# Three-stage transformer block on eight cores: query and value units of the attention in other slots, squares on ScalarE, query weights ahead of reciprocals

## The chip, the cores and the metric

One Trainium2 chip, eight cores. Each core runs the same program on its own 2048 rows of the sequence, with a halo ahead of them. The metric is the device time in microseconds of the slowest core; lower is better.

## The reference

The input is x of shape (4, 4096, 1024). Three residual layers follow one another:

```python
x = x + 0.5 * ffn(layernorm(x))
x = x + attention(layernorm(x))
x = x + 0.5 * ffn(layernorm(x))

# ffn, with x_prev = x shifted by one row
xr = mu_r * x + (1 - mu_r) * x_prev
xk = mu_k * x + (1 - mu_k) * x_prev
r = sigmoid(xr @ W_r.T)
out = r * (square(relu(xk @ W_k.T)) @ W_v.T)

# attention: 16 heads of 64, rotary position in q and k, each row sees 128 rows to both sides
qkv = x @ Wqkv + bias
probs = softmax(q @ k.T / 8 + mask)
out = (probs @ v) @ Wo + bias
```

## The kernel before

A core holds 18 tiles of 128 rows (two of them halo), taken as nine pairs p = 0 to 8. All weights lie in SBUF as f16. There are three stages: A (first feed-forward), B (attention) and C (second feed-forward). The order of the work on every engine is written out by hand; semaphores tie the engines together. Each unit of matmuls fills one of the eight PSUM banks, which `psum_plan` hands out in the order of the units.

*Stage A.* The first three pairs are interleaved in an opening (`opening`, and the same order written out in each engine's program). From pair 3 on a pair takes four key units, four receptance units and four value units on TensorE (`ffn_pair`). ScalarE evacuates the keys with a relu (`relu`), VectorE squares them in place (`square`), and the value units wait for all four squares. For each pair VectorE also does the statistics of the next rows (`stats`, `stats2`), mixes neighbouring rows for the next pair (`mix_d`, `mix_k`, `mix_r`) and multiplies and adds the gates (`gates`). `mix_d` of pair 3 waits for the receptance unit (1, 1, 1), since it overwrites what that reads. GpSimd turns variances into reciprocals (`rstd`, `rstd2`; ScalarE's normalisation waits for them) and issues the weight loads, the six halves of the attention's weights among them, by `load_q(i)`, one a pair: i = 4 and 5 are the halves of the query weights `wqq`. These loads convert f32 to f16.

*Stage B.* The work is laid out in rounds of eight slots. `b_units(p, s)` says which units of matmuls stand in slot s of round p: K (keys, two units of 256 columns twice), Q (queries), V (values, two units of 512 columns), W (output projection, in slots 1 and 5). From slot (1, 4) on each slot also has the scores of one group of four heads (`group`, `scores`), in PSUM banks 0 to 3, between its two units; from three slots later the weighted sum of an earlier group (`summed`, `weighted`). A group goes through VectorE (`maxima`), ScalarE (`exps`, which empties the bank), VectorE again (`window`, a multiplication by the mask in SBUF), a transposing DMA of `P` into `PT`, TensorE (`weighted`) and a normalisation. K and Q units are evacuated by ScalarE (`evac_qk`) into `raw`, and rotated in three operations by GpSimd (`rope`; for pair 0 and the keys of pair 1 by VectorE); `evac_qk` of a query waits for the rotation of the key with the same number. In rounds 3 to 5 the slots 1 and 5 also hold the statistics (`stats3`) for stage C's early rows. The attention's input comes from DRAM by transposing loads (`load_l2`, tile `l2f`), two for a pair.

*Stage C* is like A; its first pairs are interleaved with the last rounds of B. Its last unit is the value unit (8, 1, 1): 512 columns, gated by VectorE in two passes and stored.

## Time and profile before

| what | value |
|---|---|
| median of 3 runs | 717.03 us |
| lowest and highest | 714.13 and 719.99 us |
| profiled execution | 717.43 us |
| its span, slowest core | 715.8 us |
| spans of the eight cores | 707.4 to 715.8 us |
| busy share TensorE, VectorE, ScalarE, GpSimd | 94%, 80%, 51%, 42% |

The span runs from the first to the last instruction of the slowest core, here core 2. The profiled execution's own time is 1.6 us longer than this span. Times in the rows are microseconds from a core's start; in a timeline row the first number is the start, the second the duration, and brackets give the idle time before it and what ended it. A name like `psum<-l2f,wqq` reads: psum is written from l2f and wqq.

### The profile page before, as it was taken

The numbers are of one execution on the slowest core, as the hardware profiler recorded it, in microseconds if no ns is written. First come the engines' busy times: TensorE is split into PE (matmuls) and PEld (weight loads), VectorE is DVE, ScalarE is ACT, GpSimd is POOL, SyncE is SP. The second block draws the span as 40 slices with busy tenths as digits, with TensorE's granted clock in tenths as the row PEclk, the third lists the DMA queues.
The fourth block names the chain that finished last, engine by engine and source line by source line (L and its number), as shares of the span: only waits on it lengthen the run. The fifth ranks groups of instructions, "written<-read, shape, count | busy, mean of one in ns | idle before, by whom it ended". The sixth has DMA issues, their size and how long they took to land.

```text
span 715.8 us, 15330 instructions; the slowest of 8 cores (707.4 to 715.8 us)
## 1 busy us (share of the span) xinstructions
PE 676.0 (94%) x5634; PEld 415.9 (58%) x5634; DVE 574.1 (80%) x1182; ACT 368.6 (51%) x716; POOL 299.6 (42%) x362
## 2 busy tenths in 40 slices
PE   0899999999997999999999999999998999999997
PEld 0764555565456665657565657574753655566663
DVE  4875988898877688888888888888998777777873
ACT  3643344414435686677777767666863313333321
POOL 4310233303311197979798888797610000111100
PEclk9999999999998999999999999999999999999999
DMA  8999799988799469989898979897999844444221
GB/s 185 151 184 169 221 202 219 211 166 160 141 186 169 74 134 177 193 175 200 173 198 166 205 158 185 165 187 155 221 227 160 210 154 109 128 147 122 100 74 59
DMA packets 207529, 118.55 MB, mean 166 GB/s; under 512 B 175168, under 2 KB 190144, under 8 KB 207456
## 3 DMA queue, kind: packets, MB, share of 16 engines
q1 hardware_dynamic: 191280, 102.64, 62.9%
q0 software_dynamic: 16176, 14.94, 16.3%
q8 instruction: 45, 0.74, 0.5%
q14 instruction: 28, 0.23, 0.1%
HBM read 57.01 MB, written 32.77 MB: 125 GB/s over the span
## 4 chain that ended last, share of the span: by engine, by line
PE 44%; DVE 19%; DMA 13%; issue 9%; ACT 7%; POOL 6%; SPq 1%; DVEq 0%; POOLq 0%; ACTq 0%
PE psum L1247 9%; PE psum L1219 9%; PE psum L1266 7%; PE psum L1297 7%; ACT P L747 6%; PE psum L1287 5%; DMA PT<-P 5%; DMA wk<-wk 3%; DVE psum L967 3%; PE psum L1309 3%; DMA wqq<-wqkv 3%; DMA lnfa<-lta 2%; DVE P L1087 2%; DVE nmx L1079 2%; PE psum L1345 2%
## 5 line engine op out<-in xcount | busy, mean ns | idle before, releaser
L747 ACT ACTIVATE P<-psum,nmx 128x384 bf16<-128x384 f32 x272 | 136.0, 586 | 88.0 <-DVE nmx L1079 68.7
L290 POOL TENSOR_SCALAR mv<-mv 128x1 f32<-128x1 f32 x53 | 13.8, 261 | 313.1 <-DVE mv L866 235.3
L1079 DVE TENSOR_REDUCE nmx<-psum 128x2 f32<-128x768 f32 x136 | 123.0, 944 | 4.2 <-PE psum L1345 3.8
L351 POOL TENSOR_TENSOR rt<-raw,cosr 128x512 f16<-128x512 f16 x60 | 73.9, 1232 | 48.2 <-ACT raw L698 41.0
L1087 DVE TENSOR_TENSOR P<-P,masks 128x1024 bf16<-128x1024 bf16 x68 | 68.2, 1003 | 26.2 <-ACT P L747 26.0
L355 POOL TENSOR_TENSOR rt<-raw,sinr 128x512 f16<-128x512 f16 x60 | 77.2, 1287 | 0.0
L1219 PE MATMUL psum<-xka,wk 128*128 128x256 f16 (+1 forms) x576 | 63.6, 274 | 5.2 <-DMA wk<-wk 5.2
L1297 PE MATMUL psum<-l2f,wqq 128*128 128x256 f16 (+1 forms) x576 | 63.0, 263 | 4.5 <-DMA wqq<-wqkv 4.5
L698 ACT ACTIVATE raw<-psum,qkb_sb 128x256 f16<-128x256 f32 (+2 forms) x144 | 58.4, 484 | 16.8 <-PE psum L1297 15.8
L1297 PE MATMUL psum<-l2f,wqk 128*128 128x256 f16 (+1 forms) x576 | 66.8, 272 | 0.0
L1309 PE MATMUL psum<-wo,atfm 128*128 128x512 f16 x272 | 64.4, 380 | 0.9 <-DMA atfm<-attm 0.9
L1287 PE MATMUL psum<-wqv,l2f 128*128 128x512 f16 x272 | 64.2, 380 | 0.0
L1219 PEld LDWEIGHTS psum<-xka,wk 128*128 128x128 f16 x576 | 56.1, 101 | 13.0 <-DVE xka L926 4.7
L1266 PE MATMUL psum<-wv,kfa 128*128 128x512 f16 x272 | 60.1, 379 | 3.1 <-DVE kfa L947 3.1
L1247 PE MATMUL psum<-wr,xra 128*128 128x512 f16 x272 | 60.0, 379 | 0.0
L1266 PE MATMUL psum<-wv,kfc 128*128 128x512 f16 x256 | 58.4, 385 | 1.6 <-DVE xc L969 1.6
L1219 PE MATMUL psum<-xkc,wk 128*128 128x256 f16 x512 | 58.1, 273 | 1.0 <-DVE xc L969 1.0
L1297 PEld LDWEIGHTS psum<-l2f,wqk 128*128 128x128 f16 x576 | 52.9, 99 | 10.1 <-issue 3.8
L1297 PEld LDWEIGHTS psum<-l2f,wqq 128*128 128x128 f16 x576 | 49.6, 98 | 13.9 <-issue 7.9
L1247 PE MATMUL psum<-wr,xrc 128*128 128x512 f16 x256 | 57.1, 379 | 0.5 <-DVE xrc L941 0.5
L666 ACT ACTIVATE kfc<-psum 128x512 f16<-128x512 f32 x32 | 18.5, 594 | 70.7 <-PE psum L1219 70.7
L1219 PEld LDWEIGHTS psum<-xkc,wk 128*128 128x128 f16 x512 | 49.6, 98 | 9.0 <-DVE xc L969 1.3
(122 smaller groups left out, 1039.6 us busy)
## 6 DMA issues: line engine op xcount, KB each, us to landing
xa<-x SPq DMA_DIRECT2D x17, 512.0 KB, 11.0
x<-xa SPq DMA_DIRECT2D x17, 512.0 KB, 6.7
xp<-x SPq DMA_DIRECT2D x17, 512.0 KB, 4.3
x<-xp SPq DMA_DIRECT2D x17, 512.0 KB, 3.3
xc<-x SPq DMA_DIRECT2D x16, 512.0 KB, 4.6
out<-xc SPq DMA_DIRECT2D x15, 512.0 KB, 2.8
ln<-l2t SPq DMA_DIRECT2D x18, 256.0 KB, 7.8
wk<-wk POOLq DMA_DIRECT2D x4, 512.0 KB, 23.3
```

The lines of the kernel that those rows point to most:

```text
L351: g.tensor_tensor(AP(rt[0], ofs, tok(1)), AP(src, ofs, tok(1)), AP(cosr, ofs, [[256, 128], [0, 2], [1, 128 * n]]), ALU.mult)._wait_ge(*emp ...
L355: g.tensor_tensor(AP(rt[1], ofs, tok(1)), AP(src, 256 + ofs, [[512, 128], [-256, 2], [1, 128 * n]]), AP(sinr, ofs, [[512, 128], [256, 2], ...
L698: last = a.activation(raw[u][:, b, lo:256], bank(key)[:, 256 * b + lo:256 * (b + 1)], AF.Identity, bias=qkb[:, c:c + 1], scale=1.0 if kind ...
L747: a.activation(P[n % 2][:, 384 * j:384 * (j + 1)], pb[j][:, 0:384], AF.Exp, bias=nmx[:, i:i + 1])._wait_ge(S["rowmax"], 2 * n + j // 2 + 1 ...
L1079: v.tensor_reduce(nmx[:, 4 * (n % 2) + 2 * b:4 * (n % 2) + 2 * b + 2], AP(psum, 1024 * b, [[4096, 128], [512, 2], [1, 384]]), AX.X, ALU.ma ...
L1087: v.tensor_tensor(edges, edges, AP(mask, 256 * kind, [[768, 128], [0, 4], [128, 2], [1, 128]]), ALU.mult)._wait_ge(*emptied(("S", r, g, 3) ...
L1219: last = t.matmul(ps[:, 256 * j + lo:256 * (j + 1)], wk[:, c, 128 * (2 * u + j):128 * (2 * u + j + 1)], bufs[st]["xk"][place(st, p)][:, c, ...
L1247: last = t.matmul(ps[:, :], bufs[st]["xr"][place(st, p)][:, c, 128 * i:128 * (i + 1)], wr[:, c, 512 * h:512 * (h + 1)], start=(c == 0), st ...
L1266: last = t.matmul(ps[:, :], bufs[st]["kfm"][place(st, p)][:, c, 128 * i:128 * (i + 1)], wv[:, c, 512 * h:512 * (h + 1)], start=(c == 0), s ...
L1287: last = t.matmul(ps[:, :], ln2fm[p % 2][:, c, 128 * u:128 * (u + 1)], wqv[:, c, 512 * key[3]:512 * (key[3] + 1)], start=(c == 0), stop=(c ...
L1297: last = t.matmul(ps[:, 256 * b + lo:256 * (b + 1)], w[:, c, 128 * ch:128 * (ch + 1)], ln2fm[p % 2][:, c, lo:256], start=(c == 0), stop=(c ...
L1309: mm = t.matmul(ps[:, :], attn_fm[r % 2][:, c, :], wo[:, c, 512 * h:512 * (h + 1)], start=(c == 0), stop=False)
```

## The change

1. In a round, Q units stand in slots 4 and 6 (before: 6 and 7), and the second tile's V unit in slot 7 (before: 4). In the first rounds the V units that stood in slots (1, 4), (1, 5) and (2, 1) stand in (1, 3), (1, 5) and (1, 7). GpSimd's rotations follow the same order.
2. From pair 3 of stage A on, `square` is done by ScalarE, behind each two relus, and no longer by VectorE.
3. In the opening, the receptance units of the second column half are done for pair 1 before pair 0.
4. `load_q(5)` is issued at the start of the last pass of GpSimd's loop in stage A, ahead of the reciprocals of tiles 14 and 15.
5. Stage C's rows 2 and 3 are loaded in slot (9, 0), not (8, 6); the attention input of round 3 at slot (2, 1), not (2, 2).
6. The last value unit of stage C is split in two of 256 columns in two banks, with a gate and a store each.

```diff
-MOVED = {(0, 4): [], (1, 3): [], (1, 4): [("V", 0, 1, 0), ("V", 0, 1, 1)], (1, 5): [("V", 1, 0, 0), ("V", 1, 0, 1)],
-         (2, 1): [("V", 1, 1, 0), ("V", 1, 1, 1)]}
+MOVED = {(0, 7): [], (1, 3): [("V", 0, 1, 0), ("V", 0, 1, 1)], (1, 5): [("V", 1, 0, 0), ("V", 1, 0, 1)],
+         (1, 7): [("V", 1, 1, 0), ("V", 1, 1, 1)]}
@@ b_units
-        if s in (0, 2, 6, 7):
-            kind, u = ("K", s) if s < 4 else ("Q", 2 * (s - 6))
+        if s in (0, 2, 4, 6):
+            kind, u = ("K", s) if s < 4 else ("Q", s - 4)
-        if s in (3, 4):
-            return [("V", p, s - 3, h) for h in range(2) if (p, s, h) != (0, 3, 0)]
+        if s in (3, 7):
+            return [("V", p, s // 4, h) for h in range(2) if (p, s, h) != (0, 3, 0)]
@@ gpsimd_program
+            if p == LAST:
+                load_q(5)
             for t in range(2):
                 rstd2(2 * p - 2 + t)
...
-            load_q(p - 3)
+            if p < LAST:
+                load_q(p - 3)
...
-        for key in b_units(1, 6) + b_units(1, 7):
+        for key in b_units(1, 4) + b_units(1, 6):
...
-            for s in (0, 2, 6, 7):
+            for s in (0, 2, 4, 6):
@@ sync_program
-                if p < 4:
-                    y.wait_ge(*full(("V", p - 2, 1, 1)))
+                y.wait_ge(*full(("V", p - 2, 1, 1)))
...
-                if 1 <= p < LAST and s in ({1: 5, 2: 2}.get(p, 1), 6):
+                if 1 <= p < LAST and s in ({1: 5}.get(p, 1), 6):
...
-                if p == 8 and s == 6:
+                if p == 9 and s == 0:
                     for r in (2, 3):
                         load_c(r)
...
-        for h in range(2):
-            store_out(17, h)
+        store_out(17, 0)
+        for q in range(2):
+            y.wait_ge(*emptied(REST if q else FINAL))
+            y.dma_start(out_d[15 * 128:16 * 128, 512 + 256 * q:768 + 256 * q], x_at("c", 17)[:, 512 + 256 * q:768 + 256 * q]
+                        ).then_inc(S[f"so{XC[8] + 1}"], 16)
@@ scalar_program and vector_program, opening (the same for tensor_program)
-            for p in range(3):
+            for p in (0, 1, 2) if h == 0 else (1, 0, 2):
@@ scalar_program, stage A, pairs 3 to 8
             relu("a", p, 0)
             relu("a", p, 1)
+            square("a", p, 0)
+            square("a", p, 1)
...
             relu("a", p, 2)
             relu("a", p, 3)
+            square("a", p, 2)
+            square("a", p, 3)
@@ vector_program, stage A, pairs 3 to 8
-            square("a", p, 0)
             if p < LAST:
                 stats("a", 2 * p + 2)
                 stats("a", 2 * p + 3)
-            square("a", p, 1)
             stats2(2 * p - 2)
             stats2(2 * p - 1)
-            square("a", p, 2)
-            square("a", p, 3)
@@ vector_program, gate
+            if key == FINAL:
+                for q, which in enumerate((key, REST)):
+                    part, xq = bank(which)[:, 0:256], x_at(st, 17)[:, 512 + 256 * q:768 + 256 * q]
+                    step(v.scalar_tensor_tensor(part, bufs[st]["r_sb"][place(st, p)][:, 1, 512 + 256 * q:768 + 256 * q], 1.0,
+                                                part, ALU.add, ALU.mult)._wait_ge(*full(which)))
+                    v.tensor_tensor(xq, part, xq, ALU.add)._wait_ge(S["dve"], own[0]
+                                                                   ).then_inc(evac_sem(which), 1)
+                return
@@ tensor_program, values
+            if key == FINAL:
+                for q, part in enumerate((key, REST)):
+                    for c in range(8):
+                        last = t.matmul(bank(part)[:, 0:256], bufs[st]["kfm"][place(st, p)][:, c, 128 * i:128 * (i + 1)],
+                                        wv[:, c, 768 - 256 * (1 - q):1024 - 256 * (1 - q)], start=(c == 0), stop=(c == 7))
```

TensorE at the start of the scores, before. `l2f,wqk` are keys (x64: all of pair 1), `wqv,l2f` half a tile of values, `l2f,wqq` queries, `kT,qT` the scores of a group:

```order
L1297 MATMUL psum<-l2f_107,wqk 128x256 x64
L1287 MATMUL psum<-wqv,l2f_106 128x512 x8
L1345 MATMUL psum<-kT,qT 128x128 x24
L1287 MATMUL psum<-wqv,l2f_106 128x512 x8
L1287 MATMUL psum<-wqv,l2f_107 128x512 x8
L1345 MATMUL psum<-kT,qT 128x128 x24
L1287 MATMUL psum<-wqv,l2f_107 128x512 x8
L1297 MATMUL psum<-l2f_107,wqq 128x256 x16
L1345 MATMUL psum<-kT,qT 128x128 x24
```

And the same place now:

```order
L1321 MATMUL psum<-l2f_107,wqk 128x256 x64
L1311 MATMUL psum<-wqv,l2f_106 128x512 x16
L1321 MATMUL psum<-l2f_107,wqq 128x256 x16
L1369 MATMUL psum<-kT,qT 128x128 x24
L1321 MATMUL psum<-l2f_107,wqq 128x256 x16
L1311 MATMUL psum<-wqv,l2f_107 128x512 x8
L1369 MATMUL psum<-kT,qT 128x128 x24
L1311 MATMUL psum<-wqv,l2f_107 128x512 x8
L1321 MATMUL psum<-l2f_107,wqq 128x256 x16
L1369 MATMUL psum<-kT,qT 128x128 x24
```

Both units of V(0, 1) now stand ahead of the first scores, and a query unit too.

TensorE in slots (2, 0) to (2, 2), before (`vaug,PT` is a weighted sum):

```order
L1297 MATMUL psum<-l2f_106,wqk 128x256 x16
L1363 MATMUL psum<-vaug,PT_124 128x65 x12
L1287 MATMUL psum<-wqv,l2f_107 128x512 x8
L1345 MATMUL psum<-kT,qT 128x128 x8
L1345 MATMUL psum<-kT,qT 128x256 x8
L1287 MATMUL psum<-wqv,l2f_107 128x512 x8
L1363 MATMUL psum<-vaug,PT_125 128x65 x12
L1297 MATMUL psum<-l2f_106,wqk 128x256 x16
```

And now:

```order
L1321 MATMUL psum<-l2f_106,wqk 128x256 x16
L1387 MATMUL psum<-vaug,PT_124 128x65 x12
L1369 MATMUL psum<-kT,qT 128x128 x8
L1369 MATMUL psum<-kT,qT 128x256 x8
L1387 MATMUL psum<-vaug,PT_125 128x65 x12
L1321 MATMUL psum<-l2f_106,wqk 128x256 x16
```

Slot (2, 1) has lost its two value units and holds only scores and a weighted sum.

GpSimd at the end of stage A, before:

```order
L299 DMA wqq<-wqkv 128x8x512
L290 TENSOR_SCALAR mv_131<-mv_131 128x1
L291 TENSOR_TENSOR mv_131<-mv_131,halfc 128x1
L293 TENSOR_SCALAR mv_131<-mv_131 128x1
L290 TENSOR_SCALAR mv_131<-mv_131 128x1
L291 TENSOR_TENSOR mv_131<-mv_131,halfc 128x1
L293 TENSOR_SCALAR mv_131<-mv_131 128x1
L299 DMA wqq<-wqkv 128x8x512
```

And now:

```order
L301 DMA wqq<-wqkv 128x8x512 x2
L292 TENSOR_SCALAR mv_131<-mv_131 128x1
L293 TENSOR_TENSOR mv_131<-mv_131,halfc 128x1
L295 TENSOR_SCALAR mv_131<-mv_131 128x1
L292 TENSOR_SCALAR mv_131<-mv_131 128x1
L293 TENSOR_TENSOR mv_131<-mv_131,halfc 128x1
L295 TENSOR_SCALAR mv_131<-mv_131 128x1
```

The two halves of the query weights are issued one behind the other, ahead of both reciprocals.

## Rows read from the trace of the kernel before

**Rows 1.** All cores: span and mean granted TensorE clock.

```profile
core 2: 715.8 us, clock 0.993
...
core 6: 709.9 us, clock 0.993
```

**Rows 2.** Timeline of TensorE, core 2, seam of stages A and B.

```profile
215.74 4.16 PE L1297 MATMUL psum<-l2f,wqk 128*128 128x144 f16 x64
...
225.38 1.87 PE L1297 MATMUL psum<-l2f,wqq 128*128 128x32 f16 x64 [4.49 <-DMA wqq<-wqkv]
227.09 9.01 PE L1297 MATMUL psum<-l2f,wqk 128*128 128x256 f16 x64
...
237.76 0.51 PE L1345 MATMUL psum<-kT,qT 32*128 32x128 f16 x24
```

**Rows 3.** The same timeline on core 6.

```profile
213.73 4.16 PE L1297 MATMUL psum<-l2f,wqk 128*128 128x144 f16 x64
...
220.43 7.15 PE L1297 MATMUL psum<-l2f,wqk 128*128 128x256 f16 x64
228.75 1.90 PE L1287 MATMUL psum<-wqv,l2f 128*128 128x512 f16 x8 [1.17 <-ACT raw L698]
```

**Rows 4.** Window, core 2: engines' busy us (x), granted clock, DMA share, GB/s.

```profile
226.00:228.00 2.00, 2.00 (x52) 1.75 (x49) 1.93 (x11) 1.40 (x7) 0.00 (x0) 0.50 1.04 420
```

**Rows 5.** Timeline of TensorE, core 2: scores of slots (5, 0), (6, 0), (7, 0).

```profile
364.57 0.58 PE L1345 MATMUL psum<-kT,qT 32*128 32x384 f16 x8
...
402.01 0.58 PE L1345 MATMUL psum<-kT,qT 32*128 32x384 f16 x8
...
438.01 0.51 PE L1345 MATMUL psum<-kT,qT 32*128 32x128 f16 x16
```

**Rows 6.** Stage A, core 2: groups (busy us, mean ns | idle), timelines, line L671.

```profile
L1266 PE MATMUL psum<-wv,kfa 128*128 128x512 f16 x189 | 41.8, 379 | 3.1 <-DVE kfa L947 3.1
...
158.55 0.42 DVE L947 TENSOR_TENSOR kfa<-kfa 128x512 f16<-128x512 f16 x1
...
168.03 1.23 DVE L909 TENSOR_TENSOR xra<-lnfa 128x2048 f16<-128x2048 f16 x1 [2.04 <-DMA lnfa<-lta]
...
164.38 1.06 ACT L666 ACTIVATE kfa<-psum 128x512 f16<-128x512 f32 x2
...
L671 ACT ACTIVATE kfc<-kfc x8: 629/630/630, 515.0 to 568.7; 128x512 f16<-128x512 f16 x8
```

**Rows 7.** Timeline of VectorE, core 2, opening of stage A.

```profile
61.09 1.23 DVE L909 TENSOR_TENSOR xra<-lnfa 128x2048 f16<-128x2048 f16 x1 [11.89 <-PE psum L1247]
```

**Rows 8.** Timeline of GpSimd, core 2, end of stage A.

```profile
188.96 0.96 POOL L299 DMA_DIRECT2D wqq<-wqkv  x1 [0.20 <-issue]
204.47 0.22 POOL L290 TENSOR_SCALAR mv<-mv 128x1 f32<-128x1 f32 x1 [14.55 <-DVE mv L885]
...
207.13 0.96 POOL L299 DMA_DIRECT2D wqq<-wqkv  x1
```

**Rows 9.** SyncE's timeline from 185 us, and tile l2f from 185 to 232.

```profile
191.37 11.32 SPq L439 DMA_TRANSPOSE l2f<-ln  x2
...
209.17 11.63 SPq L439 DMA_TRANSPOSE l2f<-ln  x2
...
DMA to landing us min/median/max: 14.0/15.2/16.3
```

**Rows 10.** VectorE: timeline of core 5; group of core 2, 251 to 510.

```profile
251.68 0.70 DVE L1087 TENSOR_TENSOR P<-P,masks 128x1024 bf16<-128x1024 bf16 x1
...
253.04 1.82 DVE L1079 TENSOR_REDUCE nmx<-psum 128x2 f32<-128x768 f32 x2 [0.66 <-PE psum L1345]
...
256.06 1.51 DVE L1087 TENSOR_TENSOR P<-P,masks 128x1024 bf16<-128x1024 bf16 x1 [0.48 <-ACT P L747]
...
L1087 DVE TENSOR_TENSOR P<-P,masks 128x1024 bf16<-128x1024 bf16 x56 | 58.9, 1052 | 19.1 <-ACT P L747 18.9
```

**Rows 11.** Timeline of VectorE, core 2, end of the program.

```profile
711.69 0.69 DVE L969 TENSOR_TENSOR xc<-psum,xc 128x512 f32<-128x512 f32 x1
```

More of the change, by code:

```diff
@@ L71, in opening @@
             + u[0][0][2:3] + u[1][0][:2] + u[0][0][3:] + u[1][0][2:] + u[2][0] + half(u[0][1], 0) + half(u[1][1], 0) + half(u[2][1], 0) + turned[6] + turned[7]
-            + half(u[0][1], 1) + half(u[1][1], 1) + half(u[2][1], 1)
+            + half(u[1][1], 1) + half(u[0][1], 1) + half(u[2][1], 1)
             + half(u[0][2], 0) + half(u[0][2], 1) + u[1][2] + u[2][2])
@@ L111, in psum_plan @@
                 rotate(key, every)
+    rotate(("rest",), every)
     return fill
 FILL = psum_plan()
+FINAL, REST = ("vc", LAST, 1, 1), ("rest",)
 def by_scalar(r, g):
@@ L606, in sync_program @@
         store_out(16)
-        for h in range(2):
-            store_out(17, h)
+        store_out(17, 0)
[3 more added lines that the diff above has]
+                        ).then_inc(S[f"so{XC[8] + 1}"], 16)
         for sl in range(8):
             users = [q for q in XC if XC[q] == sl - sl % 2]
-            y.wait_ge(S[f"so{sl}"], 16 * (len(users) + (1 if sl == XC[8] + 1 else 0)))
+            y.wait_ge(S[f"so{sl}"], 16 * (len(users) + (2 if sl == XC[8] + 1 else 0)))
         for i in range(8):
@@ L1238, in recept @@
             key = ("r" + st, p, i, h)
-            if st == "a" and p == 0 and i == 1 - h:
+            if st == "a" and (p, i) == (h, 1 - h):
                 t.wait_ge(S[f"gwr{h}"], 16)
@@ L1264, in values @@
             ps = open_bank(key) if opens else bank(key)
+            if key == FINAL:
[3 more added lines that the diff above has]
+                                        wv[:, c, 768 - 256 * (1 - q):1024 - 256 * (1 - q)], start=(c == 0), stop=(c == 7))
+                        if c == 0:
+                            into_open(part, last)
+                    last.then_inc(S[f"full{FILL[part][0]}"], 1)
+                return
             for c in range(8):
@@ L1413, in tensor_program @@
         for h in range(2):
-            for p in range(3):
+            for p in (0, 1, 2) if h == 0 else (1, 0, 2):
                 for i in range(2):
```

## The prediction

> **What bounds the kernel now.** I read the spans of all cores first, then TensorE's timeline at the seam between stage A and stage B, then the waits before the instructions there, and last the lengths of the rounds of stage B. The slowest of the eight cores sets the time. It is core 2, and it ends 5.9 us after core 6 [rows 1]. The reader is to see in TensorE's timeline where this difference arises. Core 2 begins its first keys of stage B at 215.74 and its first scores at 237.76, so 22.0 us later [rows 2]; core 6 needs from 213.73 to the end of its first 512-column value unit at about 230.6, so 16.9 us [rows 3]. The 5.1 us between them are one wait of 4.49 us for the second half of the query weights, and the keys after it, which take 9.01 us on core 2 and 7.15 us on core 6 for the same 64 matmuls. The granted clock in that stretch of core 2 is 0.50, its lower level of 1.2 GHz, after TensorE had stood idle [rows 4]. From the first scores on, the two cores run alike: 478.0 us are left on core 2. Inside stage B a round takes 36.0 us where nothing disturbs it (from 402.01 to 438.01) and 37.4 us in the rounds that also prepare stage C (from 364.57 to 402.01) [rows 5]. TensorE has no gap of its own there, so moved work pays only if it takes away a wait.
>
> **The sum** is made on core 2 of the profiled execution, 717.4 us beside its span of 715.8; the median of the runs is 717.0, within their spread of 714.1 to 720.0.
>
> **ScalarE squares the keys of stage A from the fourth pair on.** Before, VectorE's 24 squares ran there; one costs it 0.42 us busy, some 0.34 us from start to start [rows 6]. TensorE lost 3.1 us waiting for squares in this stretch [rows 6]. What makes them late is a loop over VectorE: statistics, reciprocal, normalisation on ScalarE, transposing DMA, mixing, gates, and the first square of a pair stands in it before the next statistics. VectorE idles 2.04 us in each turn for the transposed rows [rows 6], so the other three squares were free; the first one shortened by 0.34 us in five pairs gives 1.7 us. Against that, ScalarE's own square is 630 ns [rows 6], two of them stand behind the last two relus (1.06 us for the two, [rows 6]), where VectorE finished 0.5 us after the relus: some 0.65 us later. The reordering in the opening lets the mixing of the fourth pair, which waited 11.89 us for a receptance product at 61.09 [rows 7], start earlier by the two units now behind it. One such 512-column unit is 1.9 us long [rows 3]; VectorE then meets products that aren't finished, and I take 1.0 us. Together -1.0 - 1.7 + 0.65 = **-2.0 us**. The bounds are -3.1 (all waits for squares gone) and 0.
>
> **The second half of the query weights is asked for ahead of the last reciprocals.** The first half is issued at 188.96. The second was issued at 207.13, since GpSimd stood 14.55 us at the reciprocal of pair 7, waiting for its statistics [rows 8]. Now both are issued one behind the other, 17 us earlier. That isn't 17 us of gain: the DMA engines are shared with stores and with the four transposing loads of the attention's input, whose issue alone held SyncE's queue for 11.32 and 11.63 us and which took 14.0 to 16.3 us to land [rows 9]. The second pair, issued from 209.17, thus landed at about 225 to 226, and the keys of pair 1, which need it, could not have begun much before the 227.09 at which they did [rows 2]. So what is late next, if the weights come early, are these rows. All of this traffic still has to be moved; it only loses the pauses between the two weight loads. I take 2.1 us for that, on top of the 2.0 us by which stage A ends earlier. TensorE's idle time then falls into smaller pieces, and I give half of the 1.86 us that the lower clock cost on the keys: 0.9 us. Together **-3.0 us**. The bounds: -5.1 (core 2 becomes like core 6) and +5 (the transposing loads of pair 0 now share the engines with two weight loads, worked out below).
>
> At this place the Trainium skill has a rule, in "DMA: Bandwidth & Descriptors", section "Queues, rings and completion order": each DMA engine takes turns between the queues that have work, packet by packet. By that rule the second weight load would only continue the share that the first had, and the sum would stay as it is; the durations in [rows 9] are what sharing looks like here, and no run here shows two weight loads behind one another at this place.
>
> **One slot without a unit.** The order rows show that the two halves of V(0, 1) now come ahead of the first scores, and that slot (2, 1) has scores and a weighted sum, but no unit. The first scores come later by two value units, 2 x 1.8 = 3.6 us, and the empty slot should give them back. It can only do so as far as the loop scores, maxima, exponentials, window, maxima can follow. On core 5 maxima start at 253.04 and the window after them ends at 257.57 [rows 10], so 4.5 us where the window took 1.51; with the 0.70 us of the window before it, it is 3.7 us. A round of 36.0 us gives 4.5 us a slot [rows 5]. The loop is thus nearly as long as the slot, and TensorE, a unit short, must stand still. Followed step by step through three slots, the scores of slot (2, 4) come 1.2 us earlier than they would with the units there, so that of 3.6 us **2.4 us are lost**; bounds 0 and 3.6. In exchange the wait of 1.17 us before V(0, 1), which cores with an undisturbed seam show [rows 3], goes, because these units now use banks long emptied. On core 2 it was hidden under the slower keys, so it counts for nothing there, but should not appear.
>
> **The even spacing of the rest.** Key and query units now alternate with others, at slots 0, 2, 4 and 6. GpSimd has the same number of rotations, spread evenly. TensorE did not wait for them, so there is nothing to gain directly. VectorE's window multiplication takes 1052 ns in the mean over this stage [rows 10], 0.7 at its shortest: whether GpSimd works beside it decides. Slots 5 to 7 had GpSimd's pause, and lose it; others gain. I take +0.1 us a round in the three rounds in which VectorE is behind, **+0.3 us**; bounds -4.5 (four rounds like the undisturbed one, 3 x 1.4 and a little) and +3 (0.4 us for each of eight windows).
>
> The Trainium skill speaks against this part: "SBUF — State Buffer", section "Who interferes with whom", states that a VectorE instruction with two SBUF inputs and a GpSimd instruction that reads SBUF exclude one another for the whole instruction. The 1.51 us beside the 0.7 us agree with it. By the rule alone an even spread moves the meetings and doesn't multiply them, and the sum would have 0 here.
>
> **The end.** The last value unit is split in halves of 256 columns with a store each. VectorE's last two passes took 0.69 us each [rows 11]; half of that beside TensorE's second half, and a smaller last store: **-0.6 us**, bounds -0.8 and 0.
>
> The moved loads (stage C's pair 1, attention input of round 3) have slots of slack and cost nothing.
>
> Sum: -2.0 - 3.0 + 2.4 + 0.3 - 0.6 = -2.9 us, so 717.4 - 2.9 = **714.5 us**.
>
> **The rivals.** *A, the seam clears wholly:* the weights and the attention's rows both land in time, since one weight load follows the other without a pause. Then the seam gives 5.1 instead of 3.0, and if the loop has slack after all the empty slot costs 0.5 instead of 2.4: 710.5 us. For it speaks that core 6 shows such a seam, against it that the transposing loads took 14 us at least. 0.15.
>
> *B, slower: the transposing loads of pair 0 starve.* Before, they were issued from 191.37, 2.4 us behind the first weight load [rows 8, 9], and landed about when it was through. If they need a pause in the weights, they now wait for both loads, till about 221 instead of the 213.7 at which stage A would be ready for the first keys. TensorE idles 7 us there, and runs some 4 us of key work at 1.2 GHz, 3 us more; the first query and second keys follow at 231 instead of 227.09. The seam then costs 4 less the 1.86 of keys already slow before, 2.2 us, in which stage A's gain is spent. With 2.4 + 0.3 - 0.6 that is +4.3: 721.7 us. It decides from the point at which pair 0 lands after some 214. 0.12.
>
> *C, the spread helps VectorE:* rounds 3 to 6 become like the undisturbed one. 1.4 us each in three rounds and a little: 714.5 - 4.8 = 709.7. Against it: the long scores follow VectorE's statistics in slots 1 and 5, which don't move. 0.07.
>
> *D, the spread hurts VectorE:* each window meets GpSimd, 0.4 us x 8 in a round that is then VectorE's in six rounds, of which half is absorbed: +9, 723.5 us. 0.05.
>
> **How the numbers follow.** The forecast has 0.61. Its own error is some 2.5 us, from the DMA seam above all. The range of 709 to 721 holds it with its error, C and half of A and B. A measurement of this kernel tells about 1% (7.2 us) from no change. Faster by more needs under 709.9: C, a third of A and the edge of the forecast, 0.15. Slower by more needs over 724.2: the far sides of B and D, 0.06. Within 1%: 0.79.
>
> **What would show it.** In the changed profile the second query load is issued within 2 us of the first; no wait for it, or under 2 us, stands before TensorE's first query unit; the keys of pair 1 begin on core 2 near 223; the waits for squares in stage A come to about 1 us and name ScalarE; slot (2, 1) is longer than 2.9 us and scores beside it are stretched; undisturbed rounds stay at 36 us, the others near 37.5. The forecast is wrong if stage B's first keys wait for the transposed rows (B), or if the rounds change by more than 0.5 us.

## The result and the profile after

The changed kernel takes 713.0 us in the median of 20 runs, against 716.8 us for the kernel before on the same chip (20 runs). The ratio is 0.9955, its 95% interval 0.9937 to 0.9973. The slowest core of the profiled execution is now core 7; core 2, the slowest before [rows 1], has gained 7.0 us. The first four kernels of the experiments ran on a chip that held its cores below full clock throughout, the kernel before included (750.5 us), so no times of them are used, only stretches of stage B, read on cores 2 and 3.

```profile
core 2: 708.8 us, clock 0.999
...
core 7: 710.9 us, clock 0.995
```

For a comparison of many kernels I cut each core's span at six points of TensorE's timeline: the first value unit of stage A, stage B's first keys, the keys of pair 1, and the scores of slots (3, 0), (8, 0) and (9, 0). In us, the median of eight cores, and the largest where it matters:

| stretch | before | after | core 2, before to after |
|---|---|---|---|
| start to stage A's first values | 63.8 | 63.4 | 64.3 to 63.9 |
| to stage B's first keys | 151.4 | 148.2 | 151.4 to 148.4 |
| to the keys of pair 1 | 7.65 (largest 11.35) | 6.70 (7.87) | 11.35 to 7.60 |
| to the scores of (3, 0) | 62.3 | 63.5 | 62.6 to 63.5 |
| to (8, 0), five rounds | 184.4 | 184.3 | 184.2 to 184.3 |
| round 8 | 37.3 | 36.3 | 39.3 to 36.3 |
| (9, 0) to the end | 202.4 | 204.5 | 202.6 to 204.9 |

Stage A became shorter, the seam too; round 8 gained a little, and from round 9 to the end 2 us were given back. Medians of stretches don't add up: the rows give 2.4 us less in all, but the median span of the eight cores fell by 3.8 (710.9 to 707.2). They also hide why core 7 is now the slowest. On it the stretch to the scores of (3, 0) took 65.95 us, since in slot (2, 6) one transposing DMA of the probabilities came late (ScalarE waited 4.33 us for it); other kernels too have single cores with longer slots there (5.2 and 5.0 us on core 5 of only_sq, where 4.4 is usual). The seam on core 2, TensorE's timeline (compare [rows 2]):

```profile
212.28 4.16 PE L1321 MATMUL psum<-l2f,wqk 128*128 128x144 f16 x64
216.37 1.06 PE L1246 MATMUL psum<-wqv,l2f 128*32 128x256 f16 x32
217.36 1.77 PE L1321 MATMUL psum<-l2f,wqq 128*128 128x32 f16 x64
219.88 7.15 PE L1321 MATMUL psum<-l2f,wqk 128*128 128x256 f16 x64 [0.76 <-DMA l2f<-ln]
226.87 3.62 PE L1311 MATMUL psum<-wqv,l2f 128*128 128x512 f16 x16
230.32 1.91 PE L1321 MATMUL psum<-l2f,wqq 128*128 128x256 f16 x16
232.16 0.51 PE L1369 MATMUL psum<-kT,qT 32*128 32x128 f16 x24
```

There is no wait for query weights; one of 0.76 us for the rows of pair 1 stands later. The 64 keys take 7.15 us, not 9.01. V(0, 1) follows with no wait, where [rows 3] have 1.17. GpSimd issues both halves together (compare [rows 8]), and the last line is what SyncE's transposing loads of `l2f` took to land, from 185 to 232 us (compare [rows 9]; the 3.2 is a later one):

```profile
184.22 1.85 POOL L301 DMA_DIRECT2D wqq<-wqkv  x2 [0.20 <-issue]
199.87 0.22 POOL L292 TENSOR_SCALAR mv<-mv 128x1 f32<-128x1 f32 x1 [13.80 <-DVE mv L896]
```

```profile
DMA to landing us min/median/max: 3.2/10.2/20.1
```

The longest now takes 20.1 us, where the longest before took 16.3: pair 0's rows landed 3.9 and 1.1 us ahead of the first keys, where before they had 8.8 and 6.0 us in hand. The stalls before stage A's values (group over 75 to 212 us, compare [rows 6]) have fallen from 3.1 to 1.3 us and name ScalarE:

```profile
L1290 PE MATMUL psum<-wv,kfa 128*128 128x512 f16 x226 | 50.0, 379 | 1.3 <-ACT kfa L678 1.3
```

Slots (2, 0) to (2, 2), TensorE, core 2:

```profile
248.63 0.51 PE L1369 MATMUL psum<-kT,qT 32*128 32x128 f16 x16
...
251.29 0.33 PE L1369 MATMUL psum<-kT,qT 32*128 32x128 f16 x2
...
255.25 0.23 PE L1369 MATMUL psum<-kT,qT 32*128 32x128 f16 x1 [0.20 <-ACT P L754]
...
261.04 0.51 PE L1369 MATMUL psum<-kT,qT 32*128 32x128 f16 x16
```

From the scores of one slot to those of the next the three slots take 2.66, 3.96 and 5.79 us, 12.41 together, where before each took 4.38. The scores around the empty slot are pulled apart: each bank waits for the exponentials.

Round 9 is where time went. ScalarE and TensorE on core 2:

```profile
519.71 2.00 ACT L754 ACTIVATE P<-psum,nmx 128x384 bf16<-128x384 f32 x4 [4.79 <-DMA PT<-P]
```

```profile
520.35 1.91 PE L1369 MATMUL psum<-kT,qT 32*128 32x384 f16 x8 [1.98 <-ACT P L754]
...
530.86 1.90 PE L1333 MATMUL psum<-wo,atfm 128*128 128x512 f16 x8 [2.05 <-DMA atfm<-attm]
```

The exponentials can't overwrite `P` until a transposing DMA has read it, and that DMA is late. SyncE's own timeline shows what stands ahead of it:

```profile
505.46 1.29 SPq L515 DMA_TRANSPOSE PT<-P  x1
506.90 1.32 SPq L535 DMA_DIRECT2D xc<-x  x2
508.37 6.56 SPq L411 DMA_TRANSPOSE lnfc<-ln  x2
515.08 3.00 SPq L515 DMA_TRANSPOSE PT<-P  x1
```

These `xc` loads are the ones that the change moved from (8, 6) to (9, 0). The last passes of VectorE (compare [rows 11]) are of half the width:

```profile
704.98 0.42 DVE L978 SCALAR_TENSOR_TENSOR psum<-rsc,psum 128x256 f32<-128x256 f16 x1
705.43 0.42 DVE L980 TENSOR_TENSOR xc<-psum,xc 128x256 f32<-128x256 f32 x1
```

From TensorE's end to the end of the span 4.2 us are left in the median, 4.9 before.

### The profile page after: what moved, and what is told of

The parts are those of the page before. It is cut to its first block, busy times and chain, and to the rows that moved or that the text cites. A ratio compares the mean times of both kernels' runs of the same rounds, so it can differ in the third digit from the quotient of the medians.

```text
span 710.9 us, 15360 instructions; the slowest of 8 cores (704.8 to 710.9 us)
## 1 busy us (share of the span) xinstructions
PE 675.5 (95%) x5642; PEld 415.2 (58%) x5642; DVE 561.2 (79%) x1160; ACT 380.5 (54%) x740; POOL 294.3 (41%) x362
## 4 chain that ended last, share of the span: by engine, by line
PE 48%; DVE 17%; issue 9%; POOL 8%; ACT 8%; DMA 6%; SPq 4%; DVEq 0%; POOLq 0%; ACTq 0%
PE psum L1262 10%; PE psum L1234 10%; PE psum L1290 9%; PE psum L1321 8%; ACT P L754 5%; PE psum L1311 4%; PE psum L1333 3%; DMA PT<-P 3%; DVE psum L986 3%; POOL rt L360 2%; POOL qT L374 2%; DVE P L1102 2%; DMA lnfa<-lta 2%; DVE nmx L1094 2%; PE psum L1369 2%
## 5 line engine op out<-in xcount | busy, mean ns | idle before, releaser
L292 POOL TENSOR_SCALAR mv<-mv 128x1 f32<-128x1 f32 x53 | 12.2, 230 | 331.4 <-DVE mv L877 247.2
L360 POOL TENSOR_TENSOR rt<-raw,sinr 128x512 f16<-128x512 f16 x60 | 73.1, 1219 | 0.0
L1321 PE MATMUL psum<-l2f,wqk 128*128 128x256 f16 (+1 forms) x576 | 64.9, 268 | 0.0
L1262 PE MATMUL psum<-wr,xrc 128*128 128x512 f16 x256 | 58.7, 387 | 0.2 <-DVE xrc L952 0.2
L1290 PE MATMUL psum<-wv,kfc 128*128 128x512 f16 x248 | 56.9, 387 | 1.6 <-DVE xc L988 1.6
```

What stands on the lines that cost most here:

```text
L360: g.tensor_tensor(AP(rt[1], ofs, tok(1)), AP(src, 256 + ofs, [[512, 128], [-256, 2], [1, 128 * n]]), AP(sinr, ofs, [[512, 128], [256, 2], ...
L1262: last = t.matmul(ps[:, :], bufs[st]["xr"][place(st, p)][:, c, 128 * i:128 * (i + 1)], wr[:, c, 512 * h:512 * (h + 1)], start=(c == 0), st ...
L1290: last = t.matmul(ps[:, :], bufs[st]["kfm"][place(st, p)][:, c, 128 * i:128 * (i + 1)], wv[:, c, 512 * h:512 * (h + 1)], start=(c == 0), s ...
L1321: last = t.matmul(ps[:, 256 * b + lo:256 * (b + 1)], w[:, c, 128 * ch:128 * (ch + 1)], ln2fm[p % 2][:, c, lo:256], start=(c == 0), stop=(c ...
```

## The experiments

Twelve kernels were run: the first four on the chip named above, the eight others on two more. "The seven slots" are those from the scores of (9, 0) to the scores of (9, 7); they took 34.6 us before and 37.4 in the changed kernel, in the median of the cores (37.9 and 36.3 on cores 2 and 3).

**The loads in round 9.** The order in slot (9, 0) alone:

```diff
                 if p == 9 and s == 0:
+                    tr("c", 4)
+                    tr("c", 5)
+                if p == 9 and s == 0:
                     for r in (2, 3):
                         load_c(r)
-                if p == 9 and s == 0:
-                    tr("c", 4)
-                    tr("c", 5)
```

> Only the order of four DMAs in SyncE's program at slot (9, 0) is changed: the two transposing loads for stage C's pair 2 go first, then the two loads of x for pair 1. Theory Q (the x loads ahead of the transposing loads hold SyncE's queue, so that the probabilities' transposes behind them are issued late): the seven slots from (9, 0) take 34.6 to 35.5 us again, where the changed kernel has 36.3 to 38.0 on most cores, and the time falls by 1.5 to 2.5 us against the changed kernel. Rival U (the new order of the units makes round 9 longer, the DMAs have nothing to do with it): the seven slots stay at 36.3 to 38.0 and the time stays within 0.5 us. Rival X (the bytes of the x loads themselves, in whatever order, delay the probabilities): the seven slots fall by under 0.7 us.

The seven slots took 36.8 us on core 2 and 38.6 on core 3, and 37.2 in the median of all cores: as slow as ever. SyncE's queue was held for a shorter time, its line for the transposing loads is 3.35 us, not 6.56:

```profile
521.46 3.35 SPq L411 DMA_TRANSPOSE lnfc<-ln  x2
524.96 1.84 SPq L535 DMA_DIRECT2D xc<-x  x2
526.95 1.28 SPq L515 DMA_TRANSPOSE PT<-P  x1
```

but the probabilities behind took longer on their way (4.6 us in the changed kernel), and ScalarE waited for them nearly as long. Landing of `PT` in this stretch, and ScalarE's line:

```profile
DMA to landing us min/median/max: 4.9/6.6/6.6
```

```profile
533.64 1.99 ACT L754 ACTIVATE P<-psum,nmx 128x384 bf16<-128x384 f32 x4 [4.16 <-DMA PT<-P]
```

In the changed kernel the probabilities were sent late, here they travel long: theory Q, the queue alone, fell. Rival X (the number of transfers under way, in whatever order) and rival U (the new order of units) both fit. The next kernel tells them apart:

```diff
                 if p == 9 and s == 0:
-                    for r in (2, 3):
-                        load_c(r)
-                if p == 9 and s == 0:
                     tr("c", 4)
                     tr("c", 5)
                 if p == 9 and s == 2:
+                    for r in (2, 3):
+                        load_c(r)
+                if p == 10 and s == 0:
                     for r in (4, 5):
                         load_c(r)
```

> Only loads in SyncE's program are moved: the x loads for stage C's pair 1 from slot (9, 0) to (9, 2), those for pair 2 from (9, 2) to (10, 0). Before, swapping their order with the transposing loads left round 9 slow, so theory Q (the blocked queue alone) has fallen. Theory X (two x loads, two transposing loads, a store and the probabilities' transposes run at the same time in slots (9, 1) to (9, 3), and each of them takes some 6.5 us in place of 4.8): the seven slots from (9, 0) take 34.3 to 35.5 us, with (9, 2) and (9, 3) at 4.7 and 5.4, and the time falls by 1.5 to 2.5 us against the changed kernel's 0.9955 of before, to about 0.992. Rival U (the new order of the units makes round 9 longer): the seven slots stay at 36.3 to 38.5 and the time stays within 0.5 us.

The seven slots took 33.8 to 34.3 us on all cores, a little less than theory X had said, and (9, 0) to the end 201.5 us in the median, 3.0 less than in the changed kernel. The time is 0.9927 of before (0.9905 to 0.995), 709.95 us. The units stand where they stood, so rival U is out. SyncE's line for the transposing loads, their landing (8.7/8.9/9.2 in the changed kernel), and ScalarE's line at the place where it had waited 4.79 us for the probabilities:

```profile
506.61 3.06 SPq L411 DMA_TRANSPOSE lnfc<-ln  x2
509.82 2.65 SPq L515 DMA_TRANSPOSE PT<-P  x1
...
515.68 1.68 SPq L535 DMA_DIRECT2D xc<-x  x2
```

```profile
DMA to landing us min/median/max: 4.6/5.1/5.5
```

```profile
517.03 1.99 ACT L754 ACTIVATE P<-psum,nmx 128x384 bf16<-128x384 f32 x4 [2.39 <-DVE nmx L1094]
```

What costs is two x loads of 512 KB under way beside two transposing loads, a store and the probabilities; one after the other nobody waits for them. This kernel also moves pair 2's x loads, from (9, 2) to (10, 0). The wait of 4.79 us ended at 519.71, before those were issued in the changed kernel (at 520.82), so it isn't theirs; how much of the later waits of round 9 is, no kernel tells apart.

**The slots.** All of stage B's places as before (units, rotations, loads; `MOVED` and the loads' lines are left out here):

```diff
-        if s in (0, 2, 4, 6):
-            kind, u = ("K", s) if s < 4 else ("Q", s - 4)
+        if s in (0, 2, 6, 7):
+            kind, u = ("K", s) if s < 4 else ("Q", 2 * (s - 6))
...
-        if s in (3, 7):
-            return [("V", p, s // 4, h) for h in range(2) if (p, s, h) != (0, 3, 0)]
+        if s in (3, 4):
+            return [("V", p, s - 3, h) for h in range(2) if (p, s, h) != (0, 3, 0)]
```

> All units, rotations and loads of stage B stand in their old slots, with the x loads of stage C's pair 1 at (8, 6); squares, opening, query weights and the split end stay as changed. Theory E (the empty slot costs 2.85 us on balance, the spread from round 3 on gives nothing, the x loads moved into round 9 cost 2 us there and gave 1 us in round 8): first scores about 3.6 us earlier than in the changed kernel, slots (2, 0) to (2, 2) at 4.38 each, round 8 back at 37.2, the seven slots from (9, 0) at 34.6 to 35.5, the time 3.5 to 4.5 us below the changed kernel. Rival R (the new places of the units help somewhere that the round lengths don't show, or the seam becomes slower with V(0, 1) behind it, whose banks are then fresh): a time within 1.5 us of the changed kernel or above it.

Slots (2, 0) to (2, 2) took 4.38 us each, round 8 took 37.3 and 39.1 on cores 2 and 3, the seven slots from (9, 0) 33.8 and 34.2. Rounds 3 to 7 were as in the changed kernel. But from the keys of pair 1 to the scores of (3, 0) it took 62.9 to 63.0 us, only 0.5 less than the changed kernel's 63.5. The 3.6 us of two units that no longer stand ahead of the scores are paid in other places: V(0, 1) waits for its banks, 1.3 us from start to start (1.17 of it idle), the four slots from the first scores to those of (2, 0) take 17.3 us, not 16.5, and those of (2, 0) to (3, 0) take 35.5, not 34.75. So the 2.85 us that theory E had for this stretch are not there. Rival R goes by the whole time and can't be judged on this chip. The same with the old round 1 and slot (2, 1) only:

```diff
-MOVED = {(0, 7): [], (1, 3): [V(0, 1)], (1, 5): [V(1, 0)], (1, 7): [V(1, 1)]}
+MOVED = {(0, 7): [], (1, 3): [], (1, 4): [V(0, 1)], (1, 5): [V(1, 0)],
+         (1, 6): [Q(1, 0), Q(1, 1)], (1, 7): [Q(1, 2), Q(1, 3)], (2, 1): [V(1, 1)]}
```

(written short: V(0, 1) is both of its units; the rotations of pair 1 and the load of round 3 go with them.)

> Only round 1 and slot (2, 1) are as before the change (values of (0, 1) in slot (1, 4), of (1, 0) in (1, 5), queries of pair 1 in (1, 6) and (1, 7), values of (1, 1) in (2, 1)); rounds 2 to 8 keep the new slots. Theory E: no empty slot, so the first scores come 3.6 us earlier, slots (2, 0) to (2, 2) take 4.38 each, and round 9 stays as slow as in the changed kernel: 2.4 to 3.1 us below it. Rival S (the loop over scores, maxima, exponentials and window was late in slots 2 and 3 of round 2 for another reason than the empty slot, as for the first long scores): slots (2, 1) and (2, 2) stay stretched by over 1 us with units in them, and the gain is under 1.5 us.

62.4 and 62.9 us for the same stretch on cores 2 and 3, 1.1 and 0.6 us below the changed kernel, not 2.4 to 3.1; the slots of round 2 were 4.38 us long, so rival S is out as well. Round 8 kept its gain (36.6 and 37.5, the latter with a disturbed first slot), round 9 its loss (37.9 and 36.8). With the swap of tr_first besides:

> The old round 1 and slot (2, 1) together with the transposing loads ahead of the x loads in slot (9, 0). Theories E and Q add up, since the two places are 230 us apart: 4 to 5.5 us below the changed kernel. If Q falls, 2.4 to 3.1 us below; if E falls, under 2.5 us.

Cores 2 and 3: 63.6 and 62.9 us for the head, 37.3 and 39.1 for the seven slots of round 9. Neither gain is there; on core 2 the head has disturbed slots, so 0.5 us more or less can't be read from it. The head again, now on another chip and with the loads where they don't hurt:

> The loads moved as in xc_later, and round 1 and slot (2, 1) as before the change. By the traces of old_head the stretch from the first keys of pair 1 to the first scores of round 3 takes 62.9 us with the old round 1 and 63.5 with the new one, so theory H (the empty slot and the longer lead ahead of the scores nearly cancel, since the banks of V(0, 1) are free and round 1 itself is 0.85 us shorter): 0.3 to 0.8 us below xc_later, hardly to be measured. Rival E (my first sum, 2.4 to 2.85 us lost to the empty slot): 2.4 us or more below xc_later.

0.9941 (0.9916 to 0.9965), 710.3 us: not to be told from xc_later. The stretch took 63.0 us in the median, against 63.5. Theory H holds in the stretch, E is out.

**The seam.** The late query weights back in place:

```diff
-            if p == LAST:
-                load_q(5)
...
-            if p < LAST:
-                load_q(p - 3)
+            load_q(p - 3)
```

> Only load_q(5), the second half of the query weights, goes back behind the reciprocals of the last pass. Theory W (the seam's gain is this load): it is issued some 15 us later and lands near 221, TensorE waits for it before the first queries of pair 0 on most cores for 2 to 5 us, and on the cores that idle long the keys of pair 1 run at the lower clock: first scores 3 to 6 us later than in the changed kernel on the slowest core, the time 3 to 5 us above it. Rival L (the transposed rows of pair 1 land at about 219.5 whatever the weights do, and the first queries only move into their shadow): under 1.5 us above the changed kernel.

0.9977 (0.9948 to 1.0005), 712.6 us. The seam was clean: 6.70 us from the first keys to those of pair 1 on seven cores, 7.16 on the eighth; no 2 to 5 us of waiting. Theory W fell. Rival L had the rows of pair 1 land at about 219.5 whatever the weights do. They landed at 217.45 on core 2, 4.6 us after the first keys, where in the changed kernel it is 7.5: so L's reason fell too, and its 1.5 us of time can't be judged, as the intervals overlap. GpSimd and the landings of both halves, core 2:

```profile
200.48 0.22 POOL L292 TENSOR_SCALAR mv<-mv 128x1 f32<-128x1 f32 x1 [14.72 <-DVE mv L893]
...
203.04 0.96 POOL L301 DMA_DIRECT2D wqq<-wqkv  x1
```

```profile
DMA to landing us min/median/max: 13.0/14.4/15.7
```

The load is still held behind a reciprocal, but is issued 9.8 us ahead of the first keys, 8.6 before, and takes 13 us, where before it took 18 on core 2. The next two take the kernel before and add one part of the change each: the early load,

```diff
+            if p == LAST:
+                load_q(5)
             for t in range(2):
                 rstd2(2 * p - 2 + t)
...
-            load_q(p - 3)
+            if p < LAST:
+                load_q(p - 3)
```

> The kernel before, with only load_q(5) moved ahead of the last reciprocals. Theory V (what clears the seam of stages A and B is VectorE's relief from the squares; the early weight load alone only hands the delay over to the transposed rows of pair 1, which wait behind two weight loads): TensorE's waits for the query weights are gone, but waits of 0.7 to 1.5 us for the rows of pair 1 stand in their place on most cores, the stretch from the first keys to the keys of pair 1 takes 7.5 to 8.5 us in the median as before (7.65), only its largest value falls from 11.35 to under 9, and the first keys begin where they did. Theory W, the prediction's (the load's time is what clears the seam): that stretch takes 6.7 to 7.0 us on most cores.

and the squares (`square` added behind ScalarE's relus, taken out of VectorE's loop, as in the change):

> The kernel before, with only stage A's squares from pair 3 on moved to ScalarE. Theory V: waits before stage A's value units fall from 3.6 us to under 2, the first keys of stage B begin 2 to 2.6 us earlier, the second half of the query weights, though in its old place, is issued at least 1 us earlier against these keys than before (9.7 to 9.9 us ahead of them, 8.6 before), and the stretch to the keys of pair 1 takes 6.7 to 7.0 us on at least six cores. The time falls to 0.993 to 0.997 of before. Theory W: this stretch stays at 7.5 us or more in the median, and the time at 0.996 to 0.998.

With the early load alone 0.9969 (0.9951 to 0.9988), with the squares alone 0.9941 (0.991 to 0.9972). The early load cleared the seam on five cores (6.70; median 6.70, largest 8.30), more than theory V had allowed, so V's numbers for it fell and theory W's came out. The squares alone cleared it on all eight, as V had it, and the first keys came 2.0 us earlier; only the stalls before values, 2.5 us, stayed above the 2 that V had named. Each of the two is enough for most cores, and together they don't add. Theory V's mechanism showed on three cores, most on core 6, where the rows of pair 1 come 1.45 us late and the keys run slowly after that:

```profile
220.39 1.77 PE L1300 MATMUL psum<-l2f,wqq 128*128 128x32 f16 x64
223.61 8.78 PE L1300 MATMUL psum<-l2f,wqk 128*128 128x256 f16 x64 [1.45 <-DMA l2f<-ln]
```

In both kernels the wait of 1.17 us before V(0, 1) came up once the keys ran at full clock (only_sq, core 2):

```profile
218.94 7.15 PE L1297 MATMUL psum<-l2f,wqk 128*128 128x256 f16 x64
227.25 1.90 PE L1287 MATMUL psum<-wqv,l2f 128*128 128x512 f16 x8 [1.17 <-ACT raw L698]
```

**Stage A.** The squares back on VectorE, from pair 3 on (and out of ScalarE's program), all else as changed:

```diff
@@ vector_program
+            square("a", p, 0)
             if p < LAST:
                 stats("a", 2 * p + 2)
                 stats("a", 2 * p + 3)
+            square("a", p, 1)
             stats2(2 * p - 2)
             stats2(2 * p - 1)
+            square("a", p, 2)
+            square("a", p, 3)
```

> Only stage A's squares from pair 3 on go back to VectorE. Theory S (the squares on VectorE lengthen the loop over statistics, reciprocal, normalisation, transposing load and mixing): TensorE's waits before value units of stage A rise from 1.0 to 1.3 us to 3 to 4, and stage B's first keys begin 1.7 to 2.5 us later. Rival N (the gain in stage A came from the opening's order): waits under 2 us and the first keys under 0.7 us later.

And the opening's old order, in each engine's program:

```diff
-            for p in (0, 1, 2) if h == 0 else (1, 0, 2):
+            for p in range(3):
```

> The changed kernel with only the opening's old order of receptance units. With VectorE's squares back the first keys of stage B came at 213.6 in the median, in the changed kernel at 211.2 and before at 215.2, so theory O (the opening gives the rest): the first keys 1.2 to 2.0 us later than in the changed kernel, and VectorE's mixing of pair 3 waits some 3 to 4 us longer for the receptance unit (1, 1, 1). Rival N (the opening gives nothing in the end, since later waits swallow it, and the rest is variation between chips): under 0.5 us later.

Times: 0.9995 (0.9973 to 1.0016) and 1.0004 (0.9979 to 1.0029). A core's start varies by over 1 us from one execution to the next, so I read the stretch from stage A's first values to stage B's first keys, which varies by 0.3 us among the cores:

| kernel | squares | opening | stretch | stalls before values |
|---|---|---|---|---|
| before | VectorE | old | 151.4 | 3.7 |
| only_sq | ScalarE | old | 150.0 | 2.5 |
| old_opening | ScalarE | old | 149.9 | 2.4 |
| sq_dve | VectorE | new | 149.5 | 2.4 |
| after | ScalarE | new | 148.2 | 1.1 |

The squares give 1.4 us and the opening 1.8, and they add up to 3.2. Taken back from the changed kernel, they are worth 1.3 and 1.7. Of my expectation for sq_dve, first keys 1.7 to 2.5 us later came out by the number (2.4), but 0.6 of it is a later start; the stalls were 2.4 us, not 3 to 4. With the early load and VectorE's squares together (sq_dve) five cores had 7.85 us or more in the seam: the transposed rows of pair 1 land 5 to 8 us after the first keys there. The opening's part is seen in VectorE's mixing of pair 3 on core 3, in old_opening and in the changed kernel:

```profile
59.42 1.23 DVE L920 TENSOR_TENSOR xra<-lnfa 128x2048 f16<-128x2048 f16 x1 [11.78 <-PE psum L1262]
```

```profile
57.07 1.23 DVE L920 TENSOR_TENSOR xra<-lnfa 128x2048 f16<-128x2048 f16 x1 [8.95 <-PE psum L1262]
```

It waits 2.8 us less for the receptance unit, not 3 to 4, and the stretch is 1.7 us shorter for it. The first keys come 2.2 us later in old_opening, a little more than theory O had; the theory stands.

Both whole times lie further above the changed kernel's 0.9955 than these stretches: 0.0040 of 716 us are 2.9 us, 0.0049 are 3.5. For sq_dve the seam adds 1.2 us in the median, and 1.7 more for slow keys on two cores. For old_opening three cores took 14.3 to 14.4 us in slots (2, 0) to (2, 2), not 12.4; why is open.

**The best version** that the runs point to: loads moved as in xc_later, and the query weights late.

> xc_later with the second half of the query weights in its old place behind the last reciprocals. Theory V: the rows of pair 1 no longer wait behind two weight loads, so the 1.2 us that TensorE waits for them on some cores (core 6 of xc_later, with keys at the lower clock behind it) go, all cores have 6.7 to 7.2 us between the first keys and those of pair 1, and the slowest core ends 0 to 2 us earlier than in xc_later: 0.990 to 0.993 of before. Theory W: waits for the query weights of over 1 us come back, and it is 1 us or more slower than xc_later.

0.9919 (0.9888 to 0.995), 710.4 us. All eight cores had 6.70 us in the seam, none waited for rows, as theory V had it. By time it can't be told from xc_later. The intervals of both overlap the changed kernel's; what separates them from it is the stretch from (9, 0) to the end, 201.5 and 202.0 us against 204.5.

## Why the prediction was right and wrong

The forecast of 714.5 us (-2.9) against 713.0 measured (-3.8) was right in direction and near in size, but the size is luck: misses of both signs cancelled. By its steps:

*Squares and opening (-2.0, bounds -3.1 and 0).* Measured -3.2, just beyond the bound. Both parts act where I put them, and both terms were undersized: squares 1.4, not 1.7 - 0.65 = 1.05; opening 1.8, not 1.0. Within the squares only the net is shown. Their price on ScalarE, which I put at 0.65 once, is in only_sq a wait before the values of five pairs, 0.3 to 0.9 us each and 2.4 in all on core 2, where VectorE's squares had made TensorE wait in three pairs, 0.7 to 1.3 us each. That the first square of a pair is the one that counts was not tested, since all four moved. The bound was the 3.1 us of waits on core 2 [rows 6]. In the median of the cores the stalls were 3.7 and fell by 2.6, and another 0.6 us of the stretch went without showing as a wait.

*Seam (-3.0).* On core 2 the keys of pair 1 moved from 227.09 to 219.88, 7.2 us, of which 3.75 belong to the seam. The cause that I gave is half of it: the weight load's place does help when it is moved alone, but VectorE's relief alone clears the seam as well, and in the changed kernel the early load gives nothing that a run could show (wqq_late: 6.70 us too). What I had not put into the sum is that the two parts are alternatives. The delay of the transposed rows that rival B described did occur, 5 us of it, and stopped 1 us short of the point from which it decides. At this place the trace agrees with the rule of the Trainium skill ("DMA: Bandwidth & Descriptors", section "Queues, rings and completion order") that engines take turns between queues: the first of two weight loads took 17.1 us as before (17.4), and the transposed rows of pair 0, now beside both loads, landed after 20.1 and 16.8 us, before after 15.5 and 14.0. That the turns go packet by packet these rows do not show. Landing of the two weight loads, core 2:

```profile
DMA to landing us min/median/max: 17.1/21.2/25.3
```

*Slower keys (-0.9).* The lower clock left core 2's keys wholly (7.15 against 9.01 us), but this paid only 0.5 us: behind full-speed keys V(0, 1) would wait 1.17 us for its banks. The prediction said that this wait "counts for nothing there", which held only as long as the keys were slow.

*Empty slot (+2.4).* Gross it was right: the three slots took 12.4 us where 9.5 would have given all back, so 2.85 of 3.6 are lost. Net, old_slots and head_xc show 0.5: the banks' wait that goes (1.3) and the 0.85 us less between the first scores and those of (2, 0) belong to the same part, and I had counted neither. The term was thus too large by about 1.9 us.

*Even spacing (+0.3).* Nothing in rounds 3 to 7; C and D are both out. The window multiplication took 1028 ns in the mean between 251 and 510 us on core 2, 1052 before, so the spread left GpSimd's effect on it nearly as it was. In round 8 all kernels with the new order on the two other chips have 36.3 to 36.6 us in the median and all with the old one 37.3 (core 2's 39.3 before held disturbed slots): -1.0, which I did not foresee. That it is the order of units and not the x loads then at (8, 6) is argued only: the slot that is longer, (8, 5), ends before they are issued.

*End (-0.6).* Measured -0.7; on the two other chips too, kernels with the split have 4.2 to 4.4 us in the median behind TensorE's end, those without it 4.9.

*Moved loads ("have slots of slack and cost nothing").* This step failed, and most. I put it at nothing; it cost 2.8 us in the seven slots from (9, 0) against before (the +2.1 in the table has the end's -0.7 in it), and 3.0 us against xc_later. I asked when the data was needed, and not what else was under way in the slot to which the loads went.

*Range and rivals.* The seam became as clean as rival A had it, but its 710.5 us were not reached, since round 9 took nearly 3 us back. Rivals B, C and D did not come about. Of the signs, the keys of pair 1 began at 219.88, not near 223, and rounds did change by more than 0.5 us, which the prediction had named as a sign of being wrong: round 8 by -1.0, the slots of round 9 by +2.8. The sum held in spite of that sign.

## What to carry to other kernels

A load that is moved must be judged by its new neighbours: look at what the queue and the engines carry there, and at the landing times of the tightest transfer, even when nobody needs the moved data yet. Two remedies for one wait are alternatives; price the second one with the first in place. When an empty slot is added or taken, sum the stretch from one fixed point to another, because banks and neighbouring rounds pay or collect the difference.

## What the runs showed of the hardware that was not expected

In round 9 everything in the crowd was slower, and what was issued later lost more. In the changed kernel the x loads, issued first, landed after 7.0 us where xc_later has 5.1, and the transposing loads of `lnfc` behind them after 8.9 in place of 5.1; in tr_first the probabilities, issued last, landed after 6.6 in place of 4.6. The place of two loads of 512 KB, 9 us earlier or later, thus decided 2 to 3 us.

A short wait ahead of the keys of pair 1 sometimes brought TensorE to its lower level of 1.2 GHz and sometimes not. Core 6 of only_wqq after its 1.45 us, and core 2 of the changed kernel after its 0.76 us, windows with engines' busy time, granted clock, DMA share and GB/s:

```profile
224.00:226.00 2.00, 2.00 (x11) 1.40 (x10) 1.93 (x10) 1.60 (x6) 0.00 (x0) 0.50 0.22 86
```

```profile
220.00:222.00 2.00, 2.00 (x20) 1.79 (x19) 1.86 (x8) 1.93 (x6) 0.00 (x0) 1.00 0.80 303
```

The length of the wait does not decide alone: in sq_dve slow keys followed waits of 1.19 and 1.30 us, and fast ones a wait of 1.41 us. Cores 5 and 6:

```profile
221.59 8.81 PE L1321 MATMUL psum<-l2f,wqk 128*128 128x256 f16 x64 [1.19 <-DMA l2f<-ln]
```

```profile
222.06 7.15 PE L1321 MATMUL psum<-l2f,wqk 128*128 128x256 f16 x64 [1.41 <-DMA l2f<-ln]
```
